# Layer norm chunks in the order 0, 2, 1, 3, with roots, token sums and the last down tiles in other places

**Trace summary.** The page is one execution under the profiler, slowest core; times in us unless marked ns, Lnnn a source line. Parts: engine busy times, 40 slices in busy tenths (PEclk is TensorE's granted clock), DMA queues, the critical chain, the costliest instruction groups (busy, mean ns, idle before and its releaser), DMA issues. The chain is left out here.

```text
span 593.9 us, 8727 instructions
## 1 busy us (share of the span) xinstructions
PE 541.0 (91%) x3280; PEld 476.6 (80%) x3280; DVE 450.6 (76%) x557; ACT 311.3 (52%) x450; POOL 272.1 (46%) x295
## 2 busy tenths in 40 slices
PE   6998997998999799999996989999969899989992
PEld 4886775775889799999986889999959789879981
DVE  3795788677687997777856998778668977957755
ACT  4686766654644545554444554444456454545422
POOL 5489484465253312333674224335841344664303
PEclk9998999999999999999997999999979999998997
DMA  7323210300402323233312233222231243313231
GB/s 260 114 71 116 80 38 34 108 1 1 141 1 107 106 74 108 105 106 107 107 36 106 72 107 105 92 94 92 82 106 72 68 146 106 107 37 108 106 107 71
DMA packets 13722, 53.54 MB, mean 90 GB/s; under 512 B 2160, under 2 KB 2160, under 8 KB 10608
## 3 DMA queue, kind: packets, MB, share of 16 engines
q1 hardware_dynamic: 13680, 52.98, 25.9%
HBM read 50.88 MB, written 2.10 MB: 89 GB/s over the span
## 5 line engine op out<-in xcount | busy, mean ns | idle before, releaser
L449 POOL TENSOR_TENSOR pair_raw<-raw 128x512 f32<-128x512 f32 x24 | 42.3, 1762 | 202.5 <-DMA raw<-in_units 202.5
L517 PE MATMUL bank<-t_hi,pair_hi 128*128 128x256 f32 x276 | 79.4, 288 | 10.1 <-DVE u2s L1406 10.1
L1047 ACT ACTIVATE pair_hi<-pair_raw 128x1024 fp32r<-128x1024 f32 x48 | 50.8, 1060 | 70.7 <-POOL pair_raw L451 66.7
L517 PE MATMUL bank<-down_hi,g_hl 128*128 128x512 f32 x200 | 78.7, 393 | 2.8 <-DVE down_lo L1366 2.8
L519 PE MATMUL bank<-t_hi,pair_lo 128*128 128x256 f32 x276 | 78.8, 285 | 0.0
L517 PE MATMUL bank<-act_hi,pair_hi 128*128 128x512 f32 (+1 forms) x216 | 78.3, 363 | 0.4 <-ACT dt_row L888 0.3
L518 PE MATMUL bank<-t_lo,pair_hi 128*128 128x256 f32 x276 | 78.5, 285 | 0.0
L518 PE MATMUL bank<-down_lo,g_hl 128*128 128x512 f32 x200 | 78.3, 391 | 0.0
L519 PE MATMUL bank<-down_hi,g_hl 128*128 128x512 f32 x200 | 78.2, 391 | 0.0
L518 PE MATMUL bank<-act_lo,pair_hi 128*128 128x512 f32 (+1 forms) x216 | 74.9, 347 | 0.0
L519 PE MATMUL bank<-act_hi,pair_lo 128*128 128x512 f32 (+1 forms) x216 | 74.6, 346 | 0.0
(11 more groups left out here) (169 smaller groups left out, 1421.5 us busy)
## 6 DMA issues: line engine op xcount, KB each, us to landing
raw<-in_units SPq DMA_DIRECT2D x24, 1024.0 KB, 4.8
down_raw<-in_downs SPq DMA_DIRECT2D x24, 512.0 KB, 3.3
pair_raw<-in_pairs SPq DMA_DIRECT2D x16, 512.0 KB, 3.3
resid<-in_x SPq DMA_DIRECT2D x8, 256.0 KB, 5.6
down_raw<-in_firsts_w SPq DMA_DIRECT2D x8, 256.0 KB, 3.9
out<-resid SPq DMA_DIRECT2D x8, 256.0 KB, 3.2
ln_b<-in_ln SPq DMA_DIRECT2D x2, 256.0 KB, 4.6
cw<-in_conv_w SPq DMA_DIRECT2D x1, 12.0 KB, 6.2
```

Of the source, the lines that this page charges most:

```text
L449: pool.tensor_tensor(total(S1), block(raw, A21), block(raw, A22), ALU.add).then_inc(sums, 1)
L517: pe.matmul(dst, w_hi, m_hi, start=start, stop=False, skip_group_check=shared)
L1047: act.activation(pair_hi[:, part, :, :, :].rearrange("p j k f -> p (j k f)"), pair_raw[:, part, :, :, :].rearrange("p j k f -> p (j k f)") ...
```

**Old kernel.**

| what | value |
|---|---|
| time, median of 3 | 598.31 us (595.85 to 599.69) |
| profiled execution, own time | 595.65 us |
| its span | 593.9 us |
| TensorE matmuls busy | 541.0 us (91%) |
| VectorE busy | 450.6 us (76%) |
| ScalarE busy | 311.3 us (52%) |
| GpSimd busy | 272.1 us (46%) |
| mean granted TensorE clock | 0.972 |

**Reference program.**

```python
def mlp_block(h):                       # h: after the Mamba-2 block and its residual
    h2 = rmsnorm(h, ln2_w)
    return h + silu(h2 @ gate_w.T) * (h2 @ up_w.T) @ down_w.T

x = layernorm(x + mamba_block_with_mlp(x))
up, gate = x @ W_up.T, silu(x @ W_gate.T)
x = layernorm(x + gate * up @ W_down.T)
```

**Modification.** The four chunks of the first three layer norms are taken in the order 0, 2, 1, 3 by moments, roots and application (`order(s)`); the last keeps 0 to 3. `weight_sums` is cut into two parts, and in the third unit of a stage (k == 2) the roots of the last two chunks come between them. The transposes stand behind product 7 and product 3 in the units with k of 2 and 3, and the splits `ln_hi` and `ln_lo` move with them. ScalarE applies the last two chunks behind the second part of `round_sums` and no longer ahead of `round_raw`. Token sums and their splits (`token_sums`, `round_t`, `rest_t`) are spread over other units. In stage 3 all four joins are in the unit with k == 1. The last unit's down tiles go to memory of their own (the first half's token sums, no longer used by then) and are loaded and split before the unit's own Silu. The cut below leaves out a renamed loop variable of the output's order, of the weights' parts' callers and of `ln_apply` (which takes chunk `order(s)[i]`), and the added semaphore `last_down_in`.

```diff
@@ -191,6 +191,16 @@
             return bank[0] if 1 <= n < CPH + 1 else B_ST
+
+        def down_of(u):
+
+            if u == UNITS - 1:
+                return [t[:, 0:WIDTH[u], :] for t in (xt0, t0_hi, t0_lo)]
+            return [t[:, 0:WIDTH[u], :] for t in (down_raw, down_hi, down_lo)]
+
+        def order(s):
+
+            return range(CPH) if s == len(STAGES) - 1 else LN_ORDER
         def heads(b):
@@ -272,8 +283,13 @@
             def load_unit_down(u):
-                sp.wait_ge(dlo, H + STEPS + u - PLAIN)
-                sp.dma_start(down_raw[:, :, :], downs[weight_of(u)]).then_inc(unit_down_in, 16)
+                if u == UNITS - 1:
+
+                    sp.wait_ge(p3_ps, BASE[3] - PLAIN)
+                else:
+                    sp.wait_ge(dlo, H + STEPS + u - PLAIN)
+                sp.dma_start(down_of(u)[0], downs[weight_of(u)][:, 0:WIDTH[u], :])\
+                    .then_inc(unit_down_in if u < UNITS - 1 else last_down_in, 16)
             for c in range(CPH):
@@ -443,25 +460,26 @@
                 n = u - PLAIN
                 pool.wait_ge(raw_in, 16 * (n + 1))
-                wait(pool, sum_lo_s[0], n)
+                wait(pool, sum_lo_s[part], n)
                 if n == 0:
-                    pool.wait_ge(plo, U0 + STEPS - 1)
-                pool.tensor_tensor(total(S1), block(raw, A21), block(raw, A22), ALU.add).then_inc(sums, 1)
-                pool.wait_ge(sums, 4 * n + 1)
-                pool.tensor_tensor(total(S2), total(S1), block(raw, A11), ALU.subtract).then_inc(sums, 1)
-                wait(pool, sum_lo_s[1], n)
-                if n == 0:
-                    pool.wait_ge(plo, U0 + STEPS)
-                pool.tensor_tensor(total(S3), block(raw, A11), block(raw, A21), ALU.subtract).then_inc(sums, 1)
-                pool.wait_ge(sums, 4 * n + 2)
-                pool.tensor_tensor(total(S4), block(raw, A12), total(S2), ALU.subtract).then_inc(sums, 1)
-
-            def rstd_of(s, t):
-                n = s * CPH + t
+                    pool.wait_ge(plo, U0 + STEPS - 1 + part)
+                if part == 0:
+                    pool.tensor_tensor(total(S1), block(raw, A21), block(raw, A22), ALU.add).then_inc(sums, 1)
+                    pool.wait_ge(sums, 4 * n + 1)
+                    pool.tensor_tensor(total(S2), total(S1), block(raw, A11), ALU.subtract).then_inc(sums, 1)
+                else:
+                    pool.tensor_tensor(total(S3), block(raw, A11), block(raw, A21), ALU.subtract).then_inc(sums, 1)
+                    pool.wait_ge(sums, 4 * n + 2)
+                    pool.tensor_tensor(total(S4), block(raw, A12), total(S2), ALU.subtract).then_inc(sums, 1)
+
+            def rstd_of(s, i):
+
+                t = order(s)[i]
+                n = s * CPH + i
                 pool.wait_ge(mv_rdy, n + 1)
                 pool.tensor_scalar(rstd[:, t:t + 1], mv[:, t, 1:2], EPS, None, ALU.add)\
                     .then_inc(ve_rdy, 1)
-                wait(pool, act_ln_rdy, n - CPH + 1)
+                wait(pool, act_ln_rdy, CPH * s)
                 pool.tensor_scalar(shift[:, t:t + 1], mv[:, t, 0:1], -1.0, None, ALU.mult)\
                     .then_inc(minus_mean, 1)
@@ -502,12 +521,14 @@
                     rstd_of(s - 1, 1)
                 if u + 1 < UNITS:
-                    weight_sums(u + 1)
+                    weight_sums(u + 1, 0)
                 if s and k == 2:
                     rstd_of(s - 1, 2)
                     rstd_of(s - 1, 3)
-            for t in range(CPH):
-                rstd_of(len(STAGES) - 1, t)
+                if u + 1 < UNITS:
+                    weight_sums(u + 1, 1)
+            for i in range(CPH):
+                rstd_of(len(STAGES) - 1, i)
@@ -792,7 +813,7 @@
                 n = half * CPH + i
-                pe.wait_ge(act_ln_rdy, half * CPH + LN_ORDER[i] + 1)
+                pe.wait_ge(act_ln_rdy, half * CPH + i + 1)
                 pe.wait_ge(h2t_lo, NCH)
                 wait(pe, lt_lo, n)
@@ -821,21 +842,17 @@
                 product5(u, half)
                 product7(u, half)
-                if ln and k == 3:
-                    ln_t(s - 1, 2)
+                if ln and k in (2, 3):
+                    ln_t(s - 1, 2 * k - 4)
                 product2(u, half)
                 product4(u, half)
                 product3(u, half)
-                if ln and k == 2:
-                    ln_t(s - 1, 0)
-                if ln and k == 3:
-                    ln_t(s - 1, 3)
+                if ln and k in (2, 3):
+                    ln_t(s - 1, 2 * k - 3)
                 if u == PLAIN:
                     down_step(STEPS - 1)
                 else:
                     down(u - 1)
-                if ln and k == 2:
-                    ln_t(s - 1, 1)
             down(UNITS - 1)
@@ -987,12 +1004,16 @@
             def down_round(u):
-                act.wait_ge(unit_down_in, 16 * (u - PLAIN + 1))
-                act.wait_ge(dlo, H + STEPS + u - PLAIN)
+                if u == UNITS - 1:
+                    act.wait_ge(last_down_in, 16)
+                    act.wait_ge(p3_ps, BASE[3] - PLAIN)
+                else:
+                    act.wait_ge(unit_down_in, 16 * (u - PLAIN + 1))
+                    act.wait_ge(dlo, H + STEPS + u - PLAIN)
+                    wait(act, down_used, u - PLAIN)
                 if u == PLAIN:
                     act.wait_ge(step_used, STEPS)
-                wait(act, down_used, u - PLAIN)
-                act.activation(down_hi[:, :, :], down_raw[:, :, :], ACT.Copy).then_inc(dhi, 1)
+                act.activation(down_of(u)[1], down_of(u)[0], ACT.Copy).then_inc(dhi, 1)
             def p1_copy(u):
@@ -1168,34 +1190,32 @@
                     ln_apply(s - 1, 0)
                     ln_apply(s - 1, 1)
+                if u == PLAIN + 2:
+                    round_t(1, 0)
+                if u == PLAIN + 3:
+                    round_t(1, 1)
+                if ln and k == 5:
+                    round_t(s + 1, 1)
+                if more:
+                    round_sums(u + 1, 0)
+                if ln and k in (2, 3):
+                    ln_hi(s - 1, 2 * k - 4)
+                if not more:
+                    down_round(u)
+                silu_first(u)
+                if more:
+                    round_raw(u + 1)
                 if ln and k == 3:
-                    ln_hi(s - 1, 1)
-                if u == PLAIN + 1:
-                    round_t(1, 0)
-                if ln and k == 4:
                     round_t(s + 1, 0)
                 if more:
-                    round_sums(u + 1, 0)
-                if ln and k == 3:
-                    ln_hi(s - 1, 2)
-                silu_first(u)
+                    round_sums(u + 1, 1)
+                if ln and k in (2, 3):
+                    ln_hi(s - 1, 2 * k - 3)
                 if s and k == 2:
                     ln_apply(s - 1, 2)
                     ln_apply(s - 1, 3)
-                if u == PLAIN + 1:
-                    round_t(1, 1)
-                if ln and k == 4:
-                    round_t(s + 1, 1)
-                if more:
-                    round_raw(u + 1)
-                    round_sums(u + 1, 1)
-                if ln and k == 2:
-                    ln_hi(s - 1, 0)
-                if ln and k == 3:
-                    ln_hi(s - 1, 3)
                 silu_second(u)
                 g_round(u)
-            down_round(UNITS - 1)
             for t in range(CPH - 1):
@@ -1363,7 +1383,7 @@
                 dve.wait_ge(dhi, H + STEPS + u - PLAIN + 1)
-                dve.tensor_tensor(down_lo[:, :, :], down_raw[:, :, :], f32(down_hi[:, :, :]), ALU.subtract)\
+                dve.tensor_tensor(down_of(u)[2], down_of(u)[0], f32(down_of(u)[1]), ALU.subtract)\
                     .then_inc(dlo, 1)
@@ -1517,10 +1537,10 @@
                 dve.tensor_tensor(resid[:, n, :], B_ACC[t][:, :], resid[:, n, :], ALU.add).then_inc(acc_free, 1)
-            def moments(s, t):
-
-                count = s * CPH + t + 1
-                dve.wait_ge(acc_free, count)
+            def moments(s, i):
+
+                t, count = order(s)[i], s * CPH + i + 1
+                dve.wait_ge(acc_free, s * CPH + max(order(s)[:i + 1]) + 1)
                 dve.bn_stats(bn[:, t, :], resid[:, STAGES[s][2] * CPH + t, :]).then_inc(bn_rdy, 1)
                 dve.wait_ge(bn_rdy, count)
@@ -1571,27 +1591,38 @@
                 sum_u2(u)
                 if s and k == 1:
-                    join(s - 1, 2)
-                    join(s - 1, 3)
+                    if s == 3:
+                        join(s - 1, 0)
+                        join(s - 1, 1)
+                    else:
+                        join(s - 1, 2)
+                        join(s - 1, 3)
                 if s and k == 2:
                     moments(s - 1, 2)
                     moments(s - 1, 3)
+                if u == PLAIN + 1:
+                    token_sums(1, 0)
+                if u == PLAIN + 2:
+                    token_sums(1, 1)
```

(57 more changed lines are left out.)

**Effect.** The edit hardly moved the run time (+0.49%).

The changed kernel took 600.95 us (median of 15), the kernel before 598.13 us beside it: a ratio of 1.0049, 95% interval 1.003 to 1.0067. It is slower by half a per cent where 585 us were forecast. One execution of the kernel with only the second Silu moved, 756 us at a granted clock of 0.65, is in a slow state and left out of its time; all the others are in the fast one.

A forecast was written before the change was run, and what follows sets the result against it. The prediction took TensorE to bound the kernel, rarely waiting from 250 us on. Its terms 2.8 + 6 + 3.5, called about 13 us, led from 598.3 to 585 us, range 573 to 594.

The forecast's parts named there:

- TensorE's long waits: Units with layer norm, from 250 us on: 11.3 us behind act_lo in two transposes and 2.5 us for raw_lo would go.
- the new wait: TensorE wants u2s near 316 us, VectorE has it near 319.6: about 3.6 us of idling in each of three stages.
- the Silu was no earlier: ScalarE: second Silu behind the second weight-sum rounding and last two layer norm chunks, no earlier than before, about 313.4 us.
- strongest rival: Late second Silu delays the gate 5 us plus a clock drop in two units per stage: about 605 us; slower, chance 0.05.
- returned clock: TensorE behind the removed transpose waits: about 6 us of clock regained, besides 11.3 us of waiting.
- a smaller clock loss: TensorE behind the expected u2s waits of about 3.6 us in each of three stages: some clock lost, no size given.
- 6 us won in the two transposing stages: Net of removed and added TensorE waits and clock there: about 6 us; nothing in the last stage.
- Token sums and joins: Moving them removes half of TensorE's 6.8 us of u2s waits from 250 us on: about 3.5 us.
- Last down tiles: Last unit: splitting them while TensorE still works removes its 2.8 us wait for down_lo, called a sure gain.

**Why the prediction was wrong.**

**What it had right.** The forecast was that TensorE's long waits in the units with the layer norm would go: those for act_lo, the rest of a transposed chunk (5.45 and 5.82 us in stages 1 and 2), and the one for raw_lo, the rest of the raw weights (2.46 us in stage 3). In their place a new wait would come one unit later for u2s, a sum that VectorE must read out of a PSUM bank before TensorE writes its next product there, at the end of the chain from the second Silu over the gate, the splits of VectorE and down_lo to u2s. Both came so. This is the main cause of the outcome: TensorE's long wait was not removed but moved to that chain, and it was longer there, 7.2, 7.2 and 6.0 us. All waits for act_lo, raw_lo, down_lo and u2s from 250 us on add up to 23.4 us before and 24.3 us after. With the second Silu put ahead of the second rounding of weight sums, and the last two layer norm chunks applied one unit later, the three waits fell to 0.6, 0.6 and 1.7 us, and the kernel took 584.57 us: a ratio of 0.9785 to the kernel before, against 1.0049 for the change as it was made.

**The term that was mis-sized: the new wait.** It was put at 3.6 us and measured 7.2 us in two stages and 6.0 us in the third. In stage 1 TensorE wanted u2s at 318.25 us (the matmul's start, 325.48, less its wait of 7.23 us). The whole trace runs 2.13 us later there than before, so that is 316.1 us of the old time, as forecast. But u2s came near 325.3 us, 323.2 us of the old time, and not at 319.6 us. Of these 3.6 us some 2.7 are the VectorE instructions that ran beside GpSimd's weight sums: pair_lo and down_lo (rests of weight sums and of down tiles) took 2.31 and 2.32 us in place of 1.22 us, g_lo (the rest of the gated product) 1.68 us. The forecast took their lengths from a trace in which these instructions did not meet GpSimd's sums in that way. With GpSimd held back until u2s was made, all were at 1.22 us and the wait at 4.5 us. Another 0.6 us is the Silu, at 316.11 us, 313.98 us of the old time, where 313.4 us were forecast; the forecast's sum also has no term for the Silu's own 0.62 us.

**Why the Silu was no earlier.** The forecast names the second rounding of weight sums and the last two layer norm chunks ahead of the second Silu as new. Both stood ahead of it on ScalarE before the change too, the chunks first and the rounding behind them; the change swapped the two. What it added is on GpSimd: two roots between the two parts of the sums. ScalarE stood 4.13 us for the last of these sums, which ran beside raw_lo of VectorE and took 2.83 us, while the Silu's input was ready near 309.8 us. With the roots alone put back behind both parts, that sum took 1.32 us, the Silu came 2.66 us earlier, two of the waits were 3.5 us, the third still 5.6 us, and the kernel took 592.17 us, a ratio of 0.9907.

**Its way to the other side.** The forecast's strongest rival was that the late Silu delays the gate by 5 us in two units of each stage, for some 605 us. It came true in one unit of each: the gate stood 5.25, 5.24 and 5.70 us in the third unit of stages 1 to 3.

**The clock.** The forecast booked about 6 us of returned clock for the waits that go and "a smaller clock loss" for those that come. The granted clock was 0.79 over 16 us behind the old wait for act_lo in stage 1 and 0.79 over 16 us around the new one for u2s: nothing came back. In stage 2 it was 0.95 from 430 to 500 us in both traces, and from 500 to 565 us, in stage 3, it fell from 0.97 to 0.95. While TensorE sat idle for u2s the clock went to the lower of its two levels, 1.2 GHz and not 2.4 GHz (0.50 from 322 to 324 us), and behind the wait the matmuls stepped 0.21 us in place of 0.12 us.

**Stages 1 to 3 together.** The forecast had 6 us won in the two transposing stages and nothing lost in the last. Measured from the copies of product 1, they lost 0.3, 1.1 and 3.3 us. In stage 3 the wait of 2.5 us for raw_lo went and one of 6.0 us for u2s came.

**Token sums and joins: near in stages 1 to 3, left out in stage 0.** Half of the 6.8 us of short waits for u2s from 250 us on were to go with the moved joins and token sums, about 3.5 us. These waits fell to 3.9 us, so 2.9 us went; no run shows which of the moves did it. Stage 0, ahead of 250 us, has no term in the forecast. There the new places of the token sums turned one wait of 3.3 us into three of 0.8, 3.0 and 1.9 us, and made one unit 2.15 us longer. With the old places back that unit had its 15.39 us again; the kernel took 598.49 us, a ratio of 1.0033 (1.0011 to 1.0055) that is not separated from 1.0049 (1.003 to 1.0067), so this share rests on the trace alone.

**Last down tiles: right.** 2.8 us were forecast; the stretch from the last copy of product 1 to the last matmul went from 16.27 to 13.23 us. On the kernel before, this part alone took 593.06 us, a ratio of 0.9925 (0.9896 to 0.9953). The rest of the change thus costs more than this part gives.

**The sum.** The forecast's terms, 2.8, 6 and 3.5 us, add up to 12.3 us and give 586 us, not 585; that is small beside the miss of 16 us.

**What to carry to other kernels.**

A wait that ends on one engine's late result can move to the next reader of the same chain when the first reader is moved out of the way, as 5.45 us for act_lo became 7.23 us for u2s here: follow the chain (here Silu, gate, splits, u2s) and ask who wants its end next and when, before booking the old wait as won. On an engine that runs in program order, place work whose input comes from a slow partner (a rounding that waits for GpSimd) behind work that is ready and that others wait for. Take the length of a VectorE instruction from a stretch in which GpSimd does what it will do there after the change.

**What the runs showed of the hardware.**

VectorE and GpSimd slowed each other only in some instructions. Beside GpSimd's weight sums the subtractions that read both operands from SBUF took 2.31 and 2.32 us in place of 1.22 us, GpSimd's sums 2.13 to 2.29 us in place of 1.29 to 1.33 us, while act_lo and u2s, which read one operand from PSUM, kept their 0.68 us. The Trainium skill, "SBUF — State Buffer", section "SBUF: two separate sides", says that VectorE with two SBUF inputs and a GpSimd instruction that reads SBUF share a pair of ports as an exclusive lock, held for the whole instruction. The trace agrees: pair_lo went from 2.31 to 1.22 us when GpSimd was held back, and the two engines ended by turns, each some 1.1 us behind the other (GpSimd's sum at 319.19 us, pair_lo at 320.27, the next sum at 321.40, g_lo at 322.48, the next sum at 323.65, down_lo at 324.72).

Equal waits did not cost equal clock. With only the Silu moved, waits of 3.15 and 3.17 us were followed by a granted clock of 0.91 over 20 us in stage 1 and 0.84 in stage 2; no run shows why. These are the two stretches in the view by stretch (PE, PEld, DVE, ACT, POOL, granted clock, DMA):

```profile
321.00:341.00 20.00, 19.11 (x125) 17.98 (x126) 18.43 (x20) 10.99 (x14) 8.11 (x6) 0.91 0.26 91
438.00:458.00 20.00, 19.23 (x116) 18.09 (x116) 17.34 (x18) 10.33 (x13) 6.87 (x5) 0.84 0.23 80
```
